# Turning the softmax shift on VectorE in 32x32 blocks instead of on TensorE

### What is the reference?

```python
scores = jnp.einsum('bhnqd,bhnkd->bhnqk', qb, kb) * scale
scores = jnp.where(allowed, scores, NEG)
attn = jax.nn.softmax(scores, axis=-1)
...
a = jnp.einsum('bhqd,bhkd->bhqk', q, k) * hd ** (-0.5)
mask = jnp.triu(jnp.ones((s, s), dtype=bool), 1)
a = jax.nn.softmax(jnp.where(mask, -1000000000.0, a), axis=-1)
```

### Which lines change?

VectorE turns the 128x32 array of parts itself, in four blocks of 32x32, into a 128x32 tile in which block u (queries 32u to 32u+31 of each query tile) lies on partitions 32u to 32u+31. Four transfers, one for each block, lay it into the two rows in pieces of 32 queries. The slots "a" and "b" leave the max ring, so the ring holds max tiles alone (8 per group in the local core, 22 in a causal one). Fewer max tiles run ahead of the first score (5 instead of 7 in the local core, 10 instead of 11 in a causal one). In the local core the transfers of the first half are now issued behind the load of the next group's first half, where they stood in front of it.

```diff
-    plan.ring = list(range(len(maxes)))
-    plan.ring.insert(plan.second + MAX_RING, "a")
-    plan.ring.append("b")
-    plan.ns, plan.nt, plan.nm = len(steps), nt, len(plan.ring)
+    plan.ns, plan.nt, plan.nm = len(steps), nt, len(maxes)
...
-    first_at = len(plan.ring[:plan.slot["a"] + 1])
-    plan.alone = first_at + (1 if local else 3)
+    plan.alone = plan.second + (1 if local else 4)
...
-        nmax2 = sb("neg_max_parts", [P, 2, P // (G * HQ), G, HQ], BF16)
-        nrow = [sb(f"neg_max_rows{i}", [2 * G * HQ, P], BF16) for i in range(2)]
+        nmax2 = sb("neg_max_parts", [P, 2, 2, G, HQ], BF16)
+        nrow = [sb(f"neg_max_rows{i}", [P, 2 * G * HQ], BF16) for i in range(2)]
...
-            def max_rows(half, group):
-
-                base = group * nm
-                slot = plan.slot["ab"[half]]
-                pe.wait_ge(s.nmax[half], group * 2 + 2)
-                pe.wait_ge(s.mfree, base + slot + 1)
-                rows = mx[slot % MAX_RING][:, :].bitcast(BF16)
-                nc.tensor.transpose(rows[:, 0:P], nmax2[:, half, :, :, :].rearrange("p a j q -> p (a j q)"),
-                                    idb[:, :]).then_inc(s.mfull, 1)
-
...
-                    pe.wait_ge(s.rows[k > 0], (group + 1) * 16)
+                    pe.wait_ge(s.rows[k > 0], (group + 1) * QUADS * 16)
...
-                            dve.wait_ge(s.mfull, base + plan.slot[e] + 1)
-                            if group:
-                                dve.wait_ge(s.rows[half], group * 16)
-                            src = mx[plan.slot[e] % MAX_RING][:, :].bitcast(BF16)
-                            v.tensor_copy(nrow[half][:, :], src[0:2 * G * HQ, 0:P]).then_inc(s.mfree, 1)
-                            continue
...
+                            dve.wait_ge(s.nmax[half], group * 2 + 2)
+                            if group:
+                                dve.wait_ge(s.rows[half], group * QUADS * 16)
+                            v.transpose(nrow[half][:, :], nmax2[:, half, :, :, :].rearrange("p a j q -> p (a j q)")
+                                        ).then_inc(s.turned[half], 1)
...
-                sp.wait_ge(s.mfree, group * plan.nm + plan.slot["ab"[half]] + 1 + MAX_RING)
-                sp.dma_start(QA[par][MROW:ROWS, half, :, :].rearrange("r j (q t) -> r (j q) t", t=P),
-                             nrow[half][:, :]).then_inc(s.rows[half], 16)
+                sp.wait_ge(s.turned[half], group + 1)
+                for u in range(QUADS):
+                    dst = QA[par][MROW:ROWS, half, :, :].rearrange("r j (q u t) -> r u (j q) t", u=QUADS, t=P // QUADS)
+                    sp.dma_start(dst[:, u, :, :],
+                                 nrow[half][u * 32:(u + 1) * 32, :]).then_inc(s.rows[half], 16)
...
-            rows(1, 0, 1)
+            if not plan.local:
+                rows(1, 0, 1)
             for group in range(2, GROUPS):
...
                 load(par, 0, b, h0)
+                if plan.local:
+                    rows(1 - par, 0, group - 1)
                 sp.wait_ge(s.sfull, (group - 1) * plan.nt)
                 load(par, 1, b, h0)
                 rows(1 - par, 1, group - 1)
-                rows(par, 0, group)
+                if not plan.local:
+                    rows(par, 0, group)
+            if plan.local:
+                rows(1, 0, GROUPS - 1)
             rows(1, 1, GROUPS - 1)
```

More of the change, by code:

```diff
@@ L52 @@
 MAX_RING, ST_RING = 2, 3
+QUADS = P // 32
 class Plan:
@@ L109, in core_plan @@
     plan.second = min(n for n, m in enumerate(maxes) if m[0] >= TPB // 2)
-    plan.ring = list(range(len(maxes)))
-    plan.ring.insert(plan.second + MAX_RING, "a")
-    plan.ring.append("b")
-    plan.ns, plan.nt, plan.nm = len(steps), nt, len(plan.ring)
+    plan.ns, plan.nt, plan.nm = len(steps), nt, len(maxes)
     plan.cleared = [] if local else [k for k, s in enumerate(steps) if s[6] is not None]
-    plan.slot = {e: n for n, e in enumerate(plan.ring)}
     LAG = 0.11
-    first_at = len(plan.ring[:plan.slot["a"] + 1])
-    plan.alone = first_at + (1 if local else 3)
+    plan.alone = plan.second + (1 if local else 4)
     plan.chunk = sum(s[0] == 0 for s in steps)
@@ L122, in core_plan @@
     c0 = sum(cols[:plan.chunk - 1]) / sum(cols)
-    weight = [0 if e == "a" or e == "b" else maxes[e][3] * len(maxes[e][1]) for e in plan.ring]
+    weight = [m[3] * len(m[1]) for m in maxes]
     def begin(g):
@@ L136, in core_plan @@
         total, done = sum(weight[at:]), 0
-        for e, w in zip(plan.ring[at:], weight[at:]):
+        for e, w in enumerate(weight[at:], at):
             t = begin(g) + (end(g) - begin(g)) * done / total
@@ L360, in stage_sems @@
                 s.nmax, s.rows = [sem(f"{name}_neg_max{i}") for i in range(2)], [sem(f"{name}_neg_max_rows{i}_stored") for i in range(2)]
+                s.turned = [sem(f"{name}_neg_max_turned{i}") for i in range(2)]
                 s.sfull = sem(name + "_score_bank_full")
@@ L403, in max_tile @@
                 qb, heads, k0, nk = plan.maxes[n]
-                slot = plan.slot[n]
-                bank = mx[slot % MAX_RING]
-                pe.wait_ge(s.mfree, base + slot + 1)
+                bank = mx[(base + n) % MAX_RING]
+                pe.wait_ge(s.mfree, base + n + 1)
                 stride = 1024 // len(heads)
@@ L419, in max_tile @@
                 mm.then_inc(s.mfull, 1)
-            def max_rows(half, group):
-                base = group * nm
-                slot = plan.slot["ab"[half]]
-                pe.wait_ge(s.nmax[half], group * 2 + 2)
-                pe.wait_ge(s.mfree, base + slot + 1)
-                rows = mx[slot % MAX_RING][:, :].bitcast(BF16)
-                nc.tensor.transpose(rows[:, 0:P], nmax2[:, half, :, :, :].rearrange("p a j q -> p (a j q)"),
-                                    idb[:, :]).then_inc(s.mfull, 1)
             def ring_event(group, e):
-                if e in ("a", "b"):
-                    max_rows("ab".index(e), group)
-                    return
                 if e in (0, plan.second):
@@ L479, in pe_core @@
             LOADS = 6 * 16
-            for e in plan.ring[:plan.alone]:
+            for e in range(plan.alone):
                 ring_event(0, e)
@@ L1057, in dve_core @@
                     base = group * nm
-                    for e in plan.ring:
-                        if e in ("a", "b"):
-                            half = "ab".index(e)
-                            dve.wait_ge(s.mfull, base + plan.slot[e] + 1)
-                            if group:
-                                dve.wait_ge(s.rows[half], group * 16)
-                            src = mx[plan.slot[e] % MAX_RING][:, :].bitcast(BF16)
-                            v.tensor_copy(nrow[half][:, :], src[0:2 * G * HQ, 0:P]).then_inc(s.mfree, 1)
-                            continue
+                    for e in range(nm):
                         qb, heads, k0, nk = plan.maxes[e]
-                        nh, slot = len(heads), plan.slot[e]
-                        dve.wait_ge(s.mfull, base + slot + 1)
+                        nh, slot = len(heads), base + e
+                        dve.wait_ge(s.mfull, slot + 1)
                         src = mx[slot % MAX_RING][:, :].rearrange("p (h k) -> p h k", h=nh)
@@ L1075, in dve_core @@
                             at = slice(half * HQ, (half + 1) * HQ)
-                            dve.wait_ge(s.mfree, base + slot + 1 + MAX_RING)
+                            dve.wait_ge(s.mfree, slot + 1 + MAX_RING)
                             v.tensor_copy(nmax2[:, half, 0, :, :], nmax[:, :, at]).then_inc(s.nmax[half], 1)
@@ L1439, in _ @@
                                     pattern=[[-1, P]], channel_multiplier=1).then_inc(s_ident, 1)
-            nc.gpsimd.memset(nmax2[:, :, :, :, :], 0.0)
             nc.gpsimd.memset(caus_n[:, :], 0.0)
```

### Where does the old version spend its time?

The page is one execution under the profiler, slowest core; times in us unless marked ns, Lnnn a source line. Parts: engine busy times, 40 slices in busy tenths (PEclk is TensorE's granted clock), DMA queues, the critical chain, the costliest instruction groups (busy, mean ns, idle before and its releaser), DMA issues.

```text
span 1062.8 us, 17140 instructions
## 1 busy us (share of the span) xinstructions
PE 899.3 (85%) x6749; PEld 484.9 (46%) x6749; DVE 697.9 (66%) x1272; ACT 523.2 (49%) x1017; POOL 166.5 (16%) x217
## 2 busy tenths in 40 slices
PE   1898998899467899999999899476889999999888
PEld 0485665566333333333334467363333333333457
DVE  7975544455877677777776346858676777777353
ACT  1441444445132466666666554131366666666742
POOL 9500000001240011111111100022011111111120
PEclk9888999999675899999999989676699999999989
DMA  6330322320023211111010000006120111110001
GB/s 169 103 67 30 97 53 64 68 47 2 0 93 76 81 45 47 46 28 43 24 46 2 1 1 2 0 1 169 44 82 25 39 31 46 46 46 2 1 1 41
DMA packets 49696, 47.95 MB, mean 45 GB/s; under 512 B 8744, under 2 KB 43216, under 8 KB 49488
## 3 DMA queue, kind: packets, MB, share of 16 engines
q1 hardware_dynamic: 47744, 46.30, 16.7%
q10 hardware_dynamic: 1872, 0.55, 0.3%
HBM read 32.80 MB, written 13.63 MB: 44 GB/s over the span
## 4 chain that ended last, share of the span: by engine, by line
PE 69%; DVE 20%; DMA 3%; ACT 3%; issue 3%; SPq 1%; POOL 1%; DVEq 0%; ACTq 0%
PE pv_bank L475 15%; PE max_bank L412 15%; PE score_bank L453 14%; DVE neg_max L1071 7%; PE max_bank L416 5%; PE max_bank L655 3%; PE score_bank L663 2%; PE score_bank L457 2%; PE max_bank L511 2%; DMA k_rows<-qk_parts 2%; ACT probs L784 2%; DVE normed L1013 1%; DVE stats L989 1%; PE score_bank L519 1%; DMA q_rows<-neg_max_rows 1%
## 5 line engine op out<-in xcount | busy, mean ns | idle before, releaser
L1071 DVE TENSOR_REDUCE neg_max<-max_bank 128x4 f32<-128x1024 f32 (+7 forms) x416 | 425.3, 1047 | 201.5 <-PE max_bank L416 200.0
L784 ACT ACTIVATE probs<-score_bank 128x512 f32<-128x512 f32 (+2 forms) x784 | 393.1, 556 | 294.0 <-PE score_bank L453 181.5
L412 PE MATMUL max_bank<-k_rows,q_rows 96*128 96x256 bf16 (+3 forms) x1024 | 267.0, 329 | 28.1 <-DVE neg_max L1071 15.9
L453 PE MATMUL score_bank<-q_rows,k_rows 98*128 98x512 bf16 (+3 forms) x1056 | 267.3, 316 | 12.3 <-ACT probs L784 6.8
L475 PE MATMUL pv_bank<-probs,v_all 128*9 128x512 f32 (+3 forms) x2112 | 202.3, 455 | 2.7 <-POOL probs L1423 2.3
L453 PEld LDWEIGHTS score_bank<-q_rows,k_rows 98*128 98x128 bf16 x1056 | 93.2, 99 | 171.2 <-ACT probs L784 91.2
L1423 POOL TENSOR_SCALAR_AFFINE_SELECT probs<-probs 128x512 f32<-128x512 f32 x128 | 81.2, 634 | 485.1 <-ACT probs L784 484.8
L412 PEld LDWEIGHTS max_bank<-k_rows,q_rows 96*128 96x128 bf16 x1024 | 97.9, 101 | 107.2 <-DVE neg_max L1071 50.3
L416 PE MATMUL max_bank<-causal_n,ident_b 128*128 128x128 bf16 x512 | 112.0, 232 | 0.0
L416 PEld LDWEIGHTS max_bank<-causal_n,ident_b 128*128 128x128 bf16 x512 | 53.0, 103 | 39.0 <-issue 6.8
L457 PE MATMUL score_bank<-local_t,ident_b 128*128 128x256 bf16 (+1 forms) x288 | 62.0, 259 | 0.0
(11 more groups left out here) (258 smaller groups left out, 849.6 us busy)
## 6 DMA issues: line engine op xcount, KB each, us to landing
q_rows<-qk_parts SPq DMA_DIRECT2D x144, 96.0 KB
k_rows<-qk_parts SPq DMA_DIRECT2D x144, 96.0 KB
qk_parts<-qk_split SPq DMA_DIRECT2D x48, 256.0 KB, 3.5
b_qkv_w<-L_attn_b_w_qkv SPq DMA_DIRECT2D x1, 1536.0 KB, 10.2
x<-L_attn_a_x SPq DMA_DIRECT2D x2, 512.0 KB, 5.9
out<-x SPq DMA_DIRECT2D x4, 256.0 KB, 2.3
q_rows<-neg_max_rows SPq DMA_DIRECT2D x48, 8.0 KB
b_out_w<-L_attn_b_w_out SPq DMA_DIRECT2D x1, 512.0 KB, 11.6
```

The lines of the kernel that those rows point to most:

```text
L412: mm = nc.tensor.matmul(bank[:, at + k:at + k + w], QA[par][0:MROW, qb // HQ, j, qb % HQ * P:(qb % HQ + 1) * P], KA[par][0:MROW, j, k0 + k ...
L453: mm = nc.tensor.matmul(bank[:, at:at + nq], KA[par][:, j, kb * P:(kb + 1) * P], QA[par][:, c, j, q0 - c * CH:q0 - c * CH + nq], start=u = ...
L784: nc.scalar.activation(PR[:, half + heads[0]:half + heads[0] + nh, 0:nq], st[n % ST_RING][:, 0:nh * nq].rearrange("p (h q) -> p h q", h=nh ...
L1071: v.tensor_reduce(nmax[:, heads[0]:heads[0] + nh, qb], src[:, :, 0:nk], AX.X, ALU.max, negate=True).then_inc(s.mfree, 1)
```

### How long did it take before?

| What | Value |
|---|---|
| median of 3 runs (lowest to highest) | 1066.71 us (1063.7 to 1070.56) |
| profiled execution: time, span | 1064.52 us, 1062.8 us |
| mean granted TensorE clock | 0.92 |
| busy, whole span: TensorE, VectorE, ScalarE, GpSimd | 899.3, 697.9, 523.2, 166.5 us |
| busy in 440 to 475 us (core f0): TensorE, VectorE, ScalarE | 32.80, 25.86, 23.60 of 35 us, granted clock 1.00 |
| busy in 130 to 150 us (local core): TensorE, VectorE, ScalarE | 18.45, 9.61, 8.97 of 20 us, granted clock 1.00 |

### Faster or slower?

The kernel now needs 3.5% less time.

The changed kernel takes 1028.24 us (median of 4 runs, 1025.68 to 1037.63) against 1066.91 us. The ratio is 0.9653 with a 95% interval of 0.9581 to 0.9724: faster by about 37 us by this ratio and by 38.7 us between the medians, inside the range of the prediction, at its lower end.

The account below looks back on a forecast made before the run. TensorE was taken to bound all three attention cores. From 1066.7 us, 33 for waits and turns and 5 for k_rows came off, and 8 and 5 for late rows were added: about 1042 us, range 1027 to 1059.

Parts of the forecast that it names:

- main step: All three attention cores: TensorE runs on at the turn instead of waiting for VectorE, sparing 26.5 us in 23 waits.
- the two for late rows: Rows landing later because four transfers replace one: 8 us added in the causal cores, 5 us in the local core.
- TensorE bounds the cores: All three attention cores: TensorE sets the time, busy 32.8 of 35 us in the second, so its waits count almost fully.
- The 48 turns themselves: Turn products on TensorE: 229 ns each, partly overlapping their neighbours, counted at about 0.15 us each, 7 us saved.
- 5 us from the waits for k_rows: Local core: loads of the next group issued earlier win back most of the 5.7 us waited for k_rows.
- 8 us for rows that come late in the causal cores: Causal cores: the last of four pieces lands about half a microsecond after the score is due, 16 times, 8 us.
- 5 us for worse waits for rows in the local core: Local core: the new order of transfers may worsen the waits for rows, most of 5.4 us, by another 5.
- The prediction's way to end slower: Local core's halves and causal second halves pay 1.8 us 32 times: 59 us against 33 saved, 1093 us; slower had 0.06.
- the 25 us that were forecast: Whole kernel: 33 and 5 us saved, 8 and 5 us added, taking 1066.7 us to about 1042 us.

### Why was the prediction right, and where its sizes were off?

The prediction was 1042 us, within 1027 to 1059; measured were 1028.24 us. Its main step was right. Of its smaller terms one was mis-sized, one was right in size but had another cause, and the two for late rows named the wrong places. Two effects were not in it.

The main cause of the gain: TensorE no longer stands still at the turn of the shift. Before, it waited 26.5 us in 23 waits until VectorE had reduced the last max tile of a half and split the maxima. With these waits alone put back into the changed kernel, and no turn, the kernel took 1055.41 us; from the first max product to the end it lost 21.9 of the 37.4 us that the change had won. With the turn left on TensorE but moved behind one more max tile, the kernel before took 1053.27 us against 1068.02, and its causal cores became 9.9 and 8.5 us shorter. The causal cores show it best. A running group there, from its first score product to that of the next group, takes 31.11 us before, 29.10 us after the change and 30.47 us with the waits put back, all at full granted clock. In the local core the wait is the smaller part (20.93, 18.72 and 19.29 us); there the waits for k_rows, 5.7 us before, went as well.

Point by point:

- **TensorE bounds the cores, and waits taken off it count almost in full: right.** The 26.9 us of waits put back cost 21.9 us, while the waits for rows became 4.5 us shorter.
- **The 48 turns themselves, at 0.15 us each, would give 7 us: mis-sized.** With 45 products of the same size put back, waiting for nothing but their bank, the kernel took 1028.25 us against 1028.24. The product alone costs nothing measurable. In one group of a causal core before, where a turn stood behind its wait, the next product started 0.10 us after the turn did.
- **5 us from the waits for k_rows: right in size, wrong in cause.** The prediction gave them to the new order of transfers. With the old order put back only 1.9 us of 5.7 came back and the kernel took 1029.54 us. The likely cause of the rest is that the rows are ready sooner: before, in one group of the local core, the transfer was issued 5.5 us after the parts were split, and the loads stood behind it in the queue; after, it was issued 1.1 us after the split, with the loads ahead of it.
- **8 us for rows that come late in the causal cores, half a microsecond in each of 16 groups: wrong place.** The prediction had the last piece land 4.6 us after the turn began. In one running group of a causal core it landed after 3.9 us, 0.2 us before the score product that needs it, and TensorE had no idle time there. Only the first group of each causal core stands still, 6.2 us in two waits, and is about 2 us longer than before.
- **5 us for worse waits for rows in the local core: wrong place.** They rose from 4.4 to 7.5 us, all in the first group; from the second group on there is no such wait left, where before there was one in nearly every group. The concern itself was sound: four transfers alone, with the turn left on TensorE, took the kernel before to 1097.64 us and its local core from 178.2 to 202.0 us, 10.9 us of it in TensorE's busy time at a lower granted clock (0.90 and not 0.97). The prediction's way to end slower, pieces so late that the kernel takes 1093 us, was met there only in the local core; the running groups of the causal cores kept their length.
- **The two terms together are right by luck.** Forecast were 13 us; the waits for rows rose by 14.5 us, all in first groups, which the prediction did not consider.
- **Not in the sum: the slot in the ring.** With the turn in a ring of two banks, the max tile behind the turn waits until VectorE has reduced the tile ahead of it. TensorE's waits for a max bank were 15.9 us before, 16.3 us with the turn merely moved, and 6.3 us without the slot: about 10 us of waiting. In time it is about 0.5 us in each running causal group: by so much the kernel before falls behind the changed kernel with the waits put back, at the turn of the first half. No run took away the slot alone. These waits are the largest part of what the gain, 37.4 us from the first max product to the end, has over the 25 us that were forecast.
- **Not in the sum: fewer max tiles ahead of the first score.** The 19.9 us of waits for rows after the change are all in first groups. With 7 tiles ahead again in the local core and 11 in the causal ones, the kernel took 1021.99 us, the local core 161.0 us instead of 168.0, part of this by a higher granted clock in its first group (0.93 and 0.77). The causal cores kept their length.

The rows of waits do not add up to the whole: they fall by 27.9 (turn), 9.6 (bank) and 5.7 (k_rows) and rise by 14.5 (rows), 28.7 us in all, and the three cores are 35.1 us shorter. The rest lies in TensorE's busy time there, which fell from 664.7 to 655.6 us; with the waits put back and no turn it was 655.9 us. So it went with the turn and not with the waits, but what part of it each piece of the turn had was not isolated.

The Trainium skill, "VectorE: DVE Perf Modes", section "The three transpose paths", says that VectorE turns independent 32x32 blocks only and that a turn on TensorE lands in PSUM. The trace agrees with what follows from it for this kernel: the 128x32 turn took 211 ns and left four blocks that needed four transfers, 192 issues instead of 48; the turn on TensorE needed a bank of the ring and a copy of 211 ns. The Trainium skill, "DMA: Bandwidth & Descriptors", section "Anatomy of one DMA — SWDGE (gpsimd) path", gives a DMA issued that way, by GpSimd, a fixed part of about 2.0 us that does not scale with its size. The transfers here were issued by SyncE, and their times are of the same kind: the last 2 KB piece of the first group landed 1.69 us after its issue began, an 8 KB transfer at the same place before took 2.13 us.

### What carries over to other kernels?

A turn of a small array on a busy engine costs by the wait it puts into that engine's order and by the buffer it takes there, more than by its own length: here 26.5 us of waiting for the parts and about 10 us for a bank, against products that cost nothing measurable. Before such a turn is moved to another engine, try it one tile later in the same order, which alone won about 15 us here (1053.27 against 1068.02 us). And count transfers by when their data is first ready: the same four transfers cost 28 us where the turn stayed in its late place, most of it in the local core, and there they left no wait in the running groups once they were issued about 4 us earlier.

### What did the runs show of the hardware?

- A turn of 128x32 bf16 in 32x32 blocks on VectorE took 211 ns, the same as the copy of 32x128 bf16 from PSUM that it replaced.
- Issuing a transfer of rows took SyncE 0.61 us whether it held 8 KB or 2 KB; four in a row took 2.58 us.
- Two executions can part by 10 us in a stage that they share: between 53 us and the first max product the granted clock was 0.59 in one (41.0 us) and 0.83 in the other (30.5 us), the two levels being 1.2 and 2.4 GHz. A core-by-core comparison keeps this out.
- Where TensorE waited more it was also slower at its work: with four transfers and the turn in its late place, TensorE was busy 172.8 us in the local core at a mean granted clock of 0.90, where it was busy 161.9 us at 0.97 before, for the same products.
